# A layer kernel whose five engines each get a new instruction order, with one split moved from GpSimd to VectorE

## The edit

Each step now has 64 slots, and every piece of every engine has a position of its own in a table: position = 64 x lag + slot, where lag 0 is sequence s+2 and lag 5 is s-3. `due` yields the pieces that a slot holds. The tables differ by engine, so that the orders of work change on PE, ACT, DVE and POOL; SyncE's list stays. The `low` differences of 12 pieces are now D for VectorE (8) and P for GpSimd (4); the letter A (ScalarE) occurs in none, so the subtraction on TensorE is not emitted. Chains that stood in one block (the expert matmuls of one sequence in two blocks of 8, the gate's small operations, the split of `rot`) are cut into pieces with places of their own. The copy that makes `route` goes from VectorE to ScalarE. The output bias is added by a bf16 matmul (`rows_1`, `out_rows`: three bf16 parts of the row) in place of an f32 one. `x1` has two buffers in place of one.

```diff
@@ -60,12 +60,29 @@
 
 B_CHUNKS = [(0, (2 * h, 2 * h + 1)) for h in range(4)] + [(1, (g,)) for g in range(PAIRS)]
 NB = len(B_CHUNKS)
-LOW_POOL = (1, 3, 5, 8, 10)
-B_SLOT, LOW_SLOT, SLOTS = 1, 2, NB + 4
 N_FIRST = 4
-PV_IN = {4: (0,), 5: (1,), 6: (2,), 7: (3,), 9: (4,), 10: (5,), 11: (6,), 12: (7,), 13: (8,), 14: (9,), 15: (10, 11)}
-EARLY = 2
-MAXIMA_IN = {0: (2,), 2: (3,), 3: (4,), 4: (5,), 5: (6,), 6: (7,), 7: (8,), 8: (9, 10)}
+LOWS = "DPDDPDDPDDPD"
+
+SLOTS = 64
+PE_AT = dict(
+    b=(194, 198, 203, 204, 217, 219, 222, 227, 229, 231, 235, 239),
+    sub=(210, 214, 215, 225, 230, 236, 237, 240, 247, 253, 256, 259),
+    a=(120, 126, 127, 132, 137, 143, 145, 148, 154, 157, 159),
+    pv=(208, 216, 224, 226, 233, 238, 241, 242, 243, 245, 251, 252), ex=180, turn=264, y=266, x1t=284, logits=292,
+    loc=298, v=142, xt=19, qk=40, e=(310, 314, 321, 325))
+ACT_AT = dict(
+    b=(194, 197, 198, 202, 205, 206, 208, 210, 213, 214, 216, 219),
+    low=(282, 285, 286, 287, 288, 320, 324, 327, 328, 329, 332, 340), copy=(211, 257), attn=259, x1h=271, xh=17,
+    v1=139, maxrows=156, rot1=33, egate=279, route=281)
+DVE_AT = dict(
+    low=(198, 202, 206, 208, 214, 216, 219, 223, 230, 231, 235, 240),
+    a=(113, 131, 132, 133, 139, 141, 143, 147, 151, 154, 161), sel=(321, 327), inv=(236, 258), add=328, z1=268,
+    x1=(273, 274), stats2=367, x1l=281, xl=29, vrest=149, lg=(284, 286, 288, 290, 291, 292), rope=41,
+    g=(296, 298, 301, 302, 320))
+POOL_AT = dict(
+    low=(144, 148, 150, 193, 195, 196, 197, 199, 201, 202, 203, 206), norm=(205, 209), rs1=256, parts=134,
+    vparts=130, seen=264, rot=12, rest=(15, 19, 21), out=338)
+LAST_AT = [dict(e=(313, 327, 333, 341), sel=(329, 340), add=357), dict(sel=(319, 319), g=(296, 298, 301, 302, 319))]
 
 CONSTS = {}
 def _layout():
...
@@ -331,14 +346,18 @@
 
-            return probs[:, pool_lows(k) % 2, 0:b_columns(k)].rearrange("p (g x) -> p g x", x=b_width(k))
+            return probs[:, lows_of("P", k) % 2, 0:b_columns(k)].rearrange("p (g x) -> p g x", x=b_width(k))
 
         def low_ready(eng, c, k):
 
-            if k in LOW_POOL:
-                after(eng, "low_pool", c, N_POOL, pool_lows(k) + 1)
+            after(eng, LOW_SEM[LOWS[k]], c, lows_of(LOWS[k]), lows_of(LOWS[k], k + 1))
+
+        def bank_free(eng, c, k):
+
+            if LOWS[k] == "P":
+                after(eng, "exp_done", c, NB, k + 1)
             else:
-                after(eng, "low_dve", c, N_DVE, dve_lows(k) + 1)
+                low_ready(eng, c, k)
 
         def is_step(s, which):
 
...
-            if slot >= SLOTS - EARLY:
-                return [(a, slot - (SLOTS - EARLY))] if has(a) else []
-            return [(b, k) for k in MAXIMA_IN.get(slot, ())] if has(b) else []
+        def due(table, name, s, slot, p, half):
+
+            at = table[name]
+            for k, pos in enumerate(at if isinstance(at, tuple) else (at,)):
+                for lag in range(6):
+                    t = s + 2 - lag
+                    where = LAST_AT[t - (B - 2)].get(name) if isinstance(t, int) and B - 2 <= t < B else None
+                    place = pos if where is None else where[k] if isinstance(where, tuple) else where
+                    if place == SLOTS * lag + slot and has(t):
+                        yield k, t, (p + lag) % 2, half(2 - lag)
 
         block = ctx.enter_context(nc.Block())
...
@@ -541,74 +565,76 @@
                 last.then_inc(s_["start_pool"], 1)
 
             def step(s, p, half):
-                n, a, b, c, d, e = s + 2, s + 1, s, s - 1, s - 2, s - 3
-                if has(d):
-                    normalise(d, 1)
-                if has(c):
-                    split_low(c, 1)
-                    split_low(c, 3)
-                if has(d):
-                    inverse_deviation(mv1, rs1, 1, d)
-                if is_step(s, -1):
-                    start_late()
-                if is_step(s, 0):
-                    start_products()
-                if has(c):
-                    split_low(c, 5)
-                    normalise(c, 0)
-                if has(b):
-                    after(pool, "a_taken", b, NCH, NCH)
-                    after(pool, "ex_ready", b)
...
+                for slot in range(SLOTS):
+                    now = s, slot, p, half
+                    for k, c, _, _ in due(POOL_AT, "low", *now):
+                        if LOWS[k] == "P":
+                            split_low(c, k)
+                    for t, c, _, _ in due(POOL_AT, "norm", *now):
+                        normalise(c, t)
+                    for _, d, _, _ in due(POOL_AT, "rs1", *now):
+                        inverse_deviation(mv1, rs1, 1, d)
+                    for _, b, _, _ in due(POOL_AT, "parts", *now):
...
+                    for _, n, _, _ in due(POOL_AT, "rot", *now):
+                        if is_step(n, 1):
+                            start_late()
+                        if not is_step(n, 0):
+                            after(pool, "roped", n, 1, 1)
+                            pool.tensor_tensor(rot[:, :, :], rot_c[:, :, :], rot_s[:, :, :], ALU.add)\
+                                .then_inc(s_["rot_done"], 1)
+                    for k, n, _, _ in due(POOL_AT, "rest", *now):
+                        if is_step(n, 0):
+                            pass
+                        elif k == 0:
+                            after(pool, "rot1_done", n, 1, 1)
+                            parts_free(pool, n)
+                            pool.tensor_tensor(rot_rest[:, :, :], rot[:, :, :], rot_1[:, :, :], ALU.subtract)\
+                                .then_inc(s_["rest_done"], 1)
+                        elif k == 1:
+                            after(pool, "rest_done", n, 1, 1)
+                            pool.nop(nofuse=True)
+                            pool.tensor_copy(rot_2[:, :, :], rot_rest[:, :, :]).then_inc(s_["rot2_done"], 1)
+                        else:
+                            after(pool, "rot2_done", n, 1, 1)
+                            pool.tensor_tensor(rot_3[:, :, :], rot_rest[:, :, :], rot_2[:, :, :], ALU.subtract)\
+                                .then_inc(s_["rot3_done"], 1)
+                            if is_step(n, 1):
+                                start_products()
+                    for _, e, _, _ in due(POOL_AT, "out", *now):
+                        output(e)
...
@@ -663,46 +689,43 @@
                            zero[:, :].broadcast_to([128, PAIRS * S // 2]), ACT.Copy).then_inc(s_["start_act"], 1)
 
             def step(s, p, half):
-                n, a, b, c, d = s + 2, s + 1, s, s - 1, s - 2
                 for slot in range(SLOTS):
-                    k = slot - B_SLOT
-                    if slot == 8 and has(c):
-                        copy_products(c, 0)
-                    if has(c) and 0 <= k < NB:
+                    now = s, slot, p, half
+                    for k, c, _, _ in due(ACT_AT, "b", *now):
                         after(act, "b_ready", c, NB, k + 1)
                         after(act, "pv_ready", c, NB, k + 1 - NB)
                         act.activation(fine(high, k), b_scores(k), ACT.Exp, scale=SCALE)
-                        if k in LOW_POOL:
-                            i = pool_lows(k)
-                            after(act, "low_pool", c, N_POOL, i - 1 if i >= 2 else (i - 1 if i else 0))
-                            to = kept_probs(k)
-                        else:
-                            to = b_scores(k)
+                        if LOWS[k] == "P":
+                            after(act, "low_pool", c, lows_of("P"), max(lows_of("P", k) - 1, 0))
+                        to = kept_probs(k) if LOWS[k] == "P" else b_scores(k)
                         act.activation(to, b_scores(k), ACT.Exp, scale=SCALE).then_inc(s_["exp_done"], 1)
...
                         act.activation(e_gate[:, :, :], below[:, :, :], ACT.Exp).then_inc(s_["egate_done"], 1)
+                    for _, d, _, _ in due(ACT_AT, "route", *now):
+                        after(act, "loc_ready", d, 1, 1)
+                        after(act, "kept_done", d, 1, 1)
+                        if is_step(d, 0):
+                            act.wait_ge(s_["late_dve"], 8)
+                        act.activation(route[0:E, :], ps_route, ACT.Copy, bias=-BIG, scale=BIG).then_inc(s_["route_done"], 1)
             all_steps(act, step)
 
         @block.vector
...
-                dve.memset(row_0[:, :], 0.0)
-                dve.memset(out_row[:, :], 0.0).then_inc(s_["late_dve"], 1)
+                dve.memset(rows_1[:, :], 0.0)
+                dve.memset(out_rows[:, :], 0.0).then_inc(s_["late_dve"], 1)
                 dve.wait_ge(s_["late_dve"], 4)
-                dve.memset(row_0[0:1, :], 1.0)
-                dve.tensor_copy(out_row[0:1, :], ps_n[0:1, 0:128]).then_inc(s_["late_dve"], 1)
+                for i in range(PARTS):
+                    dve.memset(rows_1[32 * i:32 * i + 1, :], 1.0)
```

(141 more changed lines are left out.)

329 lines of the change are left out of this document (156 added, 173 removed).

## The computation

```python
q, k, v = x @ wq + bq, x @ wk + bk, x @ wv + bv        # (16, 256, 16 heads, 8)
q, k = rope(q), rope(k)
p = softmax(q k^T / sqrt(8) + causal)
x1 = layernorm(x + (p v) @ wo + bo)
logits = x1 @ wg;  e = argmax(logits);  gate = softmax(logits)[e]
keep = (tokens before this one that chose e) < 512
y = gate * keep * (x1 @ W[e].T + b[e])
out = layernorm(x1 + y)
```

## The kernel as it stood

| | |
|---|---|
| time, median of 3 runs | 554.53 us (553.79 to 554.85) |
| profiled execution, its own time | 555.73 us |
| its span in the trace | 554.0 us |
| granted TensorE clock, mean | 0.849 of full |
| busy: PE / PEld | 371.6 us (67%) / 317.0 us (57%) |
| busy: DVE | 362.1 us (65%) |
| busy: POOL | 299.2 us (54%) |
| busy: ACT | 246.1 us (44%) |
| DMA queue q1, share of 16 engines | 49.9% |
| chain that ended last | POOL 28%, issue 21%, DVE 18%, PE 15%, SPq 7%, ACT 5%, DMA 3% |

### One profiled run, no edit

The page is one execution under the profiler, slowest core; times in us unless marked ns, Lnnn a source line. Parts: engine busy times, 40 slices in busy tenths (PEclk is TensorE's granted clock), DMA queues, the critical chain, the costliest instruction groups (busy, mean ns, idle before and its releaser), DMA issues.

```text
span 554.0 us, 13276 instructions
## 1 busy us (share of the span) xinstructions
PE 371.6 (67%) x4150; PEld 317.0 (57%) x4150; DVE 362.1 (65%) x929; ACT 246.1 (44%) x568; POOL 299.2 (54%) x524
## 2 busy tenths in 40 slices
PE   4456478676767768666775775776686576868572
PEld 3344367565746657565655665664575565656551
DVE  5578466774857767584866758486675848584635
ACT  3434545444535345353534545344454445454510
POOL 6344646446383755638284654728465473636433
PEclk9586887988888788888898888889878888878687
DMA  4779548393938365483926547392837439501000
GB/s 115 127 148 128 115 115 98 92 114 98 116 74 136 61 123 63 100 105 92 128 54 127 60 121 78 97 123 64 140 51 133 55 98 115 99 2 43 11 9 21
DMA packets 155055, 50.53 MB, mean 91 GB/s; under 512 B 113567, under 2 KB 151331, under 8 KB 155022
## 3 DMA queue, kind: packets, MB, share of 16 engines
q1 hardware_dynamic: 149118, 45.80, 49.9%
q10 hardware_dynamic: 5184, 2.36, 2.2%
q0 software_dynamic: 720, 1.97, 1.2%
HBM read 30.70 MB, written 14.68 MB: 82 GB/s over the span
## 4 chain that ended last, share of the span: by engine, by line
POOL 28%; issue 21%; DVE 18%; PE 15%; SPq 7%; ACT 5%; DMA 3%; POOLq 1%; DVEq 1%; ACTq 0%
DVE low L868 4%; POOL rs L476 4%; DVE row_max L877 4%; POOL low L515 4%; SPq L419 3%; POOL rot L596 3%; POOL rot_rest L602 2%; POOL y_out L489 2%; POOL all_parts L504 2%; POOL two_parts L502 2%; PE ps_ab L1083 2%; PE ps_m L1019 2%; DVE z L843 2%; PE ps_n L1130 1%; PE ps_m L1020 1%
## 5 line engine op out<-in xcount | busy, mean ns | idle before, releaser
L674 ACT ACTIVATE high<-ps_ab 128x448 f16<-128x448 f32 (+1 forms) x192 | 101.2, 527 | 151.8 <-PE ps_ab L1083 146.9
L877 DVE TENSOR_REDUCE row_max<-ps_ab 128x2 f32<-128x512 f32 (+3 forms) x176 | 108.7, 635 | 73.3 <-PE ps_ab L1093 73.3
L515 POOL TENSOR_TENSOR low<-probs,high 128x448 f16<-128x448 f32 (+1 forms) x80 | 78.7, 984 | 39.2 <-ACT probs L681 39.1
L1063 PE MATMUL ps_ab<-mask_b_bf,ident_bf 128*128 128x128 bf16 (+1 forms) x192 | 51.9, 270 | 58.5 <-DVE low L868 58.3
L1109 PE MATMUL ps_pv<-v_mov,high 128*128 128x64 bf16 x768 | 76.4, 204 | 9.0 <-DVE low L868 8.6
L868 DVE TENSOR_TENSOR low<-ps_ab,high 128x448 f16<-128x448 f32 (+1 forms) x112 | 67.0, 598 | 20.4 <-ACT ps_ab L681 20.4
L1083 PE MATMUL ps_ab<-q_plain,k_diag 128*128 128x128 bf16 (+1 forms) x768 | 78.5, 234 | 0.0
L1109 PE MATMUL ps_pv<-v_mov,low 128*128 128x64 bf16 x768 | 75.3, 203 | 0.0
L1093 PE MATMUL ps_ab<-k_plain,q_diag 128*128 128x192 bf16 (+3 forms) x512 | 74.6, 265 | 0.0
L1109 PEld LDWEIGHTS ps_pv<-v_mov,high 128*128 128x128 f16 x768 | 63.0, 106 | 16.7 <-DVE low L868 10.4
L502 POOL TENSOR_TENSOR two_parts<-pv_rows 128x128 f32<-128x128 f32 x32 | 14.7, 459 | 105.6 <-DVE inv_den L853 105.3
(11 more groups left out here) (178 smaller groups left out, 939.4 us busy)
## 6 DMA issues: line engine op xcount, KB each, us to landing
plain_parts<-rot SPq DMA_DIRECT2D x180, 64.0 KB, 2.0
k_plain<-plain_parts SPq DMA_DIRECT2D x16, 384.0 KB, 3.8
q_diag<-plain_parts SPq DMA_DIRECT2D x32, 192.0 KB, 5.1
q_plain<-plain_parts SPq DMA_DIRECT2D x16, 384.0 KB, 6.0
k_diag<-plain_parts SPq DMA_DIRECT2D x32, 192.0 KB, 6.5
v_mov<-v_parts SPq DMA_DIRECT2D x64, 48.0 KB, 2.2
x_in<-in_L_attn_x_dram SPq DMA_DIRECT2D x16, 128.0 KB, 2.2
x_res<-in_L_attn_x_dram SPq DMA_DIRECT2D x16, 128.0 KB, 2.3
```

Of the source, the lines that this page charges most:

```text
L515: pool.tensor_tensor(fine(low, k), kept_probs(k), fine(high, k), ALU.subtract).then_inc(s_["low_pool"], 1)
L674: act.activation(fine(high, k), b_scores(k), ACT.Exp, scale=SCALE)
L877: last = dve.tensor_reduce(row_max[:, NBLK - 1 - j, groups[0]:groups[-1] + 1], scores[:, :, col:col + width(j)], AX.X, ALU.max)
L1063: return pe.matmul(v, ident_bf[:, :], rows, start=True, stop=False, skip_group_check=True)
```

## Measured

Change in run time: -19.0%.

The kernel went from 554.69 us to 450.74 us (445.84 to 453.61), a ratio of 0.8097 with a 95% interval of 0.8025 to 0.8169. The forecast was 520 us with 492 to 552 as its range: right in direction, far too small.

A forecast was written before the change was run, and what follows sets the result against it. The order of work, with two TensorE waits of 7.4 us a step, was taken to bound the kernel. A third of that, plus 0.3 us bias, minus 0.3 us waits, was put at 2.3 us a step, 34 us over 15: 520 us (492 to 552).

The forecast's parts named there:

- No engine is full, the order bounds a step: Steady part: TensorE and VectorE each idle about 10 us of a 30.6 us step; TensorE's two waits take 7.4 us a step.
- None of this makes 2% by itself: Moved difference and route copy: VectorE 0.2 us a step more, GpSimd 1.0 less; bf16 bias may save 0.3 of TensorE's 0.9.
- a third of the 7.4 us: TensorE's waits for VectorE's differences and GpSimd's normalised rows, 7.4 us a step: a third was expected to go through interleaving.
- other work for TensorE to do meanwhile: Interleaved experts' blocks, second pass's banks and gate operations give TensorE work while VectorE or GpSimd catch up.
- Minus 0.3 us for new waits: New waits cost 0.3 us a step, as VectorE's gate piece now stands behind the q and k matmuls.
- Strict orders couple the engines: Stalls at GpSimd's second rotary piece and ScalarE's attention copy: 1 us a step net loss, 570 us; chance of slower 0.19.

## Looking back

### Why the prediction was right in direction and wrong in size

**The main cause.** A step of the kernel before was bound by a loop across engines. GpSimd normalised the first half of a sequence, then had in its list the maxima parts, two differences, the v parts, the rotary sum and its split, and the output of an older sequence, and only then normalised the second half: 17.2 us almost without a pause. TensorE stood for that second half before the turn; from the turn to the next first half it was another 14.3 us, in the chain of work mostly VectorE's list up to the inverse that GpSimd waited for. The change takes the stretch between the halves from 17.2 to 4.2 us, and the step from 30.6 to 24.0 us on average: 15 steps of 6.6 us are 99 of the 104 us. (The first steps are shorter; in the middle of the run eight whole steps took 32.0 us each before and 24.4 us after, and "a middle step" means one of these.) The runs support the loop piece by piece: with the old orders put back the kernel took 556 us; with the output moved from between the halves 533 us; with the experts' second half also moved behind the turn and VectorE's inverse ahead of a maxima piece 513 us; and with the rotary copy on ScalarE later (no gain alone, 518 us) and the last two rotary pieces behind the second half 496.5 us. That is 56 of the 104 us by the ratio of 0.899, and with four differences on GpSimd in that order it is 485 us. TensorE's idle time in a middle step went with them, from 9.4 us with the old orders to 8.4, 6.6, 7.5 and 6.5 us, and is 4.2 us in the changed kernel. That the rest of the gain is the same loop is argued from the traces and not shown by a run.

**"No engine is full, the order bounds a step": right.** With all four orders and the five differences put back and everything else of the change kept, the kernel took 556.2 us, a ratio of 0.9997 to before. The forecast read 153.2 us as five steps; they are 4.8 steps of 32 us, and TensorE's idle time of about 10 us a step was right all the same.

**"None of this makes 2% by itself": right for two pieces, wrong for the split.** The forecast counted 0.3 us a step, 4.5 us in all, for the bf16 bias. The bias matmuls did fall, from 0.8 to 0.4 us a step, but the run with the old orders shows nothing of it within its interval of 0.4%. It counted the difference that moves from GpSimd to VectorE as 0.2 us more for VectorE and 1.0 less for GpSimd and of no weight. With five differences on GpSimd again, the changed kernel took 478.3 us against 449.4: 29 us, 6%.

**The failed step: "a third of the 7.4 us".** It took two waits of TensorE (for the differences and for the normalised rows) as the quarry, and a fraction of them as the yield, with no row to say why a third. Both went almost whole, from 7.4 to 0.3 us a step, and TensorE's idle time fell by 5.5 us in a middle step, from 9.7 to 4.2, where the sum had 2.3. (Its own terms add up to 2.5 us a step, or 517 us, which changes nothing.) The waits were symptoms of one loop, so they went together. The loop could be read beforehand: GpSimd waited 6.8 us for the inverse of the first half and then worked 17 us in a row to the second, and the chain of work ran through its list. The forecast never added that up, and of the reason that it gave, other work for TensorE to do meanwhile, the part that was tried was worth nothing: with the four expert pieces put together again in two blocks the changed kernel took 451.9 us.

**A term that the sum did not have: TensorE's busy time.** For the same 256 to 258 matmuls a step it fell from 22.2 to 20.2 us, a quarter of what a middle step gained, of which the bias is 0.4 us. The mean granted clock rose meanwhile from 0.88 to 0.97, where 1.0 is 2.4 GHz and the lower level is 1.2 GHz. The Trainium skill (Perfetto Trace Analysis, Matmul Optimizations) says that TensorE scales its power with its utilization; in this pair of traces the granted clock goes that way, with TensorE idle for 30% of a middle step before and 17% after. Other pairs here do not: with five differences on GpSimd the changed kernel's TensorE was idle for 18% of a step at a clock of 0.85, and in the kernel of the old orders that took 518 us it was idle for 27% at 0.93. So part of the gain, and most of what the split of the differences is worth in the changed kernel, shows as TensorE's busy time at another clock, and what in an order sets the clock is open.

**"Minus 0.3 us for new waits": not the issue.** VectorE's gate piece behind the q and k products cost next to nothing: VectorE waited there once, for 1.4 us, in the whole run.

**"Strict orders couple the engines" was the way to the other side, and it is real.** Only GpSimd's new order with the others' old ones took 600.2 us, only TensorE's 609.2 us, and the changed kernel with GpSimd's old order 635.9 us. None was seen by pricing an engine alone, as each list is fitted to when its inputs come: GpSimd's new list alone stood 7.7 us at its v parts.

**What is left open.** By the ratios 37 us lie between the old orders with those pieces moved and four differences (485 us) and the changed kernel (449 us). They were not taken apart, beyond this: the cut of the experts' pieces is not among them. What binds a step now is not one wait either: DMA queues are 76% busy in the middle steps, VectorE 88% (21.4 of 24.4 us), and the chain has the DMA of the maxima's rows at 9%; bringing that one earlier made the kernel slower (462.7 us).

### What to carry to other kernels

When several in-order engines pass work round and none is full, follow one dependency round a whole step, through each engine's list, and add up what stands between its two visits to the same engine. If the chain of work passes through all of it without a wait, every piece in it that the dependency does not need can be taken off, until the next path binds (4 us taken off gave 1.6 here), and the waits seen along it go together. Move pieces off one at a time and look again: two rotary pieces taken from between the halves cost 11 us in one place and gave 18 us in another. Compare TensorE's busy time and granted clock as well as its idle time, since one difference moved ahead of the rotary sum cost 20 us without any more idle time. New orders of several engines have to be judged together: one engine's list from the other schedule made the kernel 8 to 14% slower than before.

### What the runs showed of the hardware

In some steps of the changed kernel VectorE's sum with the experts (two instructions) takes up to 3.5 us, not 0.6: of its 30 records the median is 0.35 us and the longest 2.81. The two timelines, VectorE and then GpSimd, changed kernel:

```profile
265.91 3.47 DVE L883 SCALAR_TENSOR_TENSOR z<-y_sel,gate_kept,xn 128x128 f32<-128x128 f32 x2
269.31 0.68 DVE L918 TENSOR_REDUCE row_max<-ps_ab 128x4 f32<-128x512 f32 x1
```

```profile
266.61 0.62 POOL L629 CAST rot<-rot_rest 128x512 bf16<-128x512 f32 x1
267.19 0.93 POOL L539 TENSOR_TENSOR low<-probs,high 128x384 f16<-128x384 f32 x1
268.07 1.15 POOL L632 TENSOR_TENSOR rot<-rot_rest,rot 128x512 bf16<-128x512 f32 x1
```

The second of the two instructions, all of whose tensors lie in SBUF, ends at 269.4 us, just after three GpSimd instructions in a row (266.61 to 269.22). The 30 records took 20.9 us against 9.8 us before the change, 11 us more of VectorE's busy time. The Trainium skill (SBUF — State Buffer, Who interferes with whom) says that a VectorE instruction with two inputs in SBUF contends with a GpSimd instruction that reads SBUF, over a pair of ports that one of them holds alone. The trace agrees, except that here the hold outlasts one GpSimd instruction and covers three. That the port is the cause was not isolated by a run. Nor did it set the time: two z2 buffers left the 30 records at 18.4 us and the kernel at 451.7 us, with the experts in two blocks the records took 25.4 us and the kernel 451.9 us, and with five differences on GpSimd they took 9.6 us and the kernel 478.3 us.
